# Causal attention: the third score product of a unit stands behind all turned-score products

## The chip, the cores and the metric

The kernel runs on one core of a Trainium2 chip. The metric is the device time of one launch in microseconds. The engines named here are TensorE (PE, matmuls; PEld is its weight load), VectorE (DVE), ScalarE (ACT), GpSimd (POOL) and SyncE (SP, which here only issues DMAs). Each works through its own queue of instructions in order and waits on semaphores.

## The reference

The reference is a chain of twelve small transformer layers over a state x of 2 x 128 x 256 with a context of 2 x 2048 x 256. The change is in one of them, a causal cross attention with 16 heads of width 16, in which queries come from the normalised state and keys and values are both the context as it is:

```python
x = x + _L1_xattn_ref(_layernorm(x, axis=-1), ctx_2048, ctx_2048)

scores = jnp.einsum('bhqd,bhkd->bhqk', qh, kh) / math.sqrt(hd)
causal = ki <= qi          # qi = row + (2048 - 128)
scores = jnp.where(causal[None, None], scores, MASKED_BIAS)
attn = jax.nn.softmax(scores, axis=-1)
out = jnp.einsum('bhqk,bhkd->bhqd', attn, vh)
```

Only the last 127 keys can be masked, so the mask touches the last 128 of the 2048 columns.

## The kernel before

The layer is class `Causal` (with its base `Keys`). It works on 32 units, one for each pair of batch and head. For a unit it needs a 128 x 2048 score matrix twice:

- as scores, queries on the partitions (`scores(u, n)`, L1562, n = 0 to 3, 512 keys each). They serve only to find each query's maximum. The four products alternate between PSUM banks 0 and 1, and each waits until VectorE has reduced the product two places before it (`"reduced"`, count 4u + n - 1). The last has a second small matmul for the mask (L1564). VectorE reduces each to one column (`larger`, L1691), then the four columns and a constant to the negative maximum (L1702). GpSimd splits this into two bf16 numbers and writes them into the query rows (L1497, L1498; semaphore `"shift"`).
- as turned scores, keys on the partitions (`keys_queries(u, h)`, L1573, half h of 8 chunks of 128 keys, banks 2 and 3 or 4 and 5, mask in L1575). The shift is in these products already, so ScalarE only takes the exponential of a half (L1638), and the value products (`product`, L1414, in `Keys`) contract it against the values.

Keys and queries are split into bf16 parts that stand on 96 of the partitions. The query rows have to be turned before use. `turn(t)` does two small turns: `turn_max(t - 1)` (L1551) for unit t - 1 with its shift, for which it waits on `"shift"`, and `turn_next(t + 1)` (L1548) for the scores of unit t + 1. ScalarE copies both to SBUF at once (L1645, `"turned_sb"`), which the next step begins by waiting for.

The loop `for t in range(33)` in `tensor` (L1591) is a software pipeline written out by hand. In step t, TensorE works on the scores of unit t, the turned scores of unit t - 2 and the values of unit t - 3. Every fourth step, from t = 7 on, `gather` (L1422) brings four finished units back in place in bank 7; VectorE's `normalize` (L1713) adds the masked keys' share to it (L1718, semaphore `"sums_read"`), takes the reciprocal (L1720) and writes the result (L1722). The value products of the same step wait for `"sums_read"` (L1582), since they write bank 7 again.

SP loads a unit's key rows with three DMAs (L1402, 384 KB together) into one of four slots. The load for unit u waits until half 1 of unit u - 4 is done, which is in step u - 2. Behind it goes one transfer of up to 256 KB for later layers (L1541) in steps up to t = 22. `scores(t, 0)` waits for the rows.

The order of the work is what is written in these loops. No planner is involved.

Of the kernel before, what the change touches and what calls it, by code (L numbers as in the profile page):

```python
# [86 lines left out]
class Core:  # L87
# [38 lines left out]
    def s(self, name):  # L126
        if name not in self.sems:
            self.sems[name] = self.ctx.enter_context(self.nc.semaphore(name))
        return self.sems[name]
# [34 lines left out]
class Norm:  # L164
# [13 lines left out]
    @staticmethod  # L178
    def vector(k, dve, o, n):
        for b in range(B):  # L180
            Norm.stats(k, dve, o, b)
        Norm.scaled(k, dve, o, n)
# [28 lines left out]
    @staticmethod  # L211
    def tensor(k, pe, n):
        for b in range(B):
            pe.wait_ge(k.s("norm_xn"), 2 * n + b + 1)
            last = turn_batch(k, pe, k.xn, b, 7, b * D)
        last.then_inc(k.s("norm_turned"), 1)
# [196 lines left out]
class Gated:  # L413
# [129 lines left out]
    def add_last(self, dve, o, b):  # L543
        k, n = self.k, self.LAST - 1
        dve.wait_ge(k.s("block_y"), n + 1 + b)
        at = b * BLOCKS_MOE + n - self.FIRST
        o.step(dve.scalar_tensor_tensor(k.x[:, b], k.ps[:, 6 + b, b * D:(b + 1) * D], k.cw[:, at:at + 1], k.x[:, b], ALU.mult, ALU.add))
# [895 lines left out]
class Causal(Keys):  # L1443
# [99 lines left out]
    def tensor(self, pe):  # L1543
        k, s = self.k, self.s
        def turn_next(u):
            if u == 16:
                pe.wait_ge(*self.at("queries", 3))
            return pe.matmul(k.ps[0:99, 6, P:2 * P], self.queries[:, u * P:u * P + 99], k.ident16, start=True, stop=True)  # L1548
        def turn_max(u):
            pe.wait_ge(*self.at("shift", u + 1))  # L1550
            return pe.matmul(k.ps[0:99, 6, 0:P], self.queries[:, u * P:u * P + 99], k.ident16, start=True, stop=True)  # L1551
        def turn(t):
            if t >= 1:
                last = turn_max(t - 1)
            if t < 31:
                last = turn_next(t + 1)
            last.then_inc(s("turned"), 1)
        def scores(u, n):
            if 4 * u + n >= 2:
                pe.wait_ge(*self.at("reduced", 4 * u + n - 1))  # L1560
            b = k.ps[:, n % 2, :]
            last = pe.matmul(b, self.turned[0:96, u % 2, 1], self.rows[0:96, u % 4, n * 512:(n + 1) * 512], start=True, stop=(n < 3))  # L1562
            if n == 3:
                last = pe.matmul(b[:, 384:512], k.ident16, k.neg16, start=False, stop=True)  # L1564
            last.then_inc(s("scores"), 1)
        def keys_queries(u, h):
            if u >= 1:
                pe.wait_ge(*self.at("exp", 2 * u + h - 1))
            q = self.turned[0:99, u % 2, 0]
            r = self.rows[0:99, u % 4]  # L1570
            for ch in range(8 * h, 8 * h + 8):
                out = k.ps[:, 2 + ch // 4, ch % 4 * P:ch % 4 * P + P]
                last = pe.matmul(out, r[:, ch * P:(ch + 1) * P], q, start=True, stop=(ch < 15))  # L1573
            if h == 1:
                last = pe.matmul(out, k.ident16, self.neg_t, start=False, stop=True)  # L1575
            last.then_inc(s("keys_queries"), 1)
        def product(u, h, bank=7):
            pe.wait_ge(*self.at("exp", 2 * u + h + 1))
            if h == 0 and u >= 1 and bank == 7:
                pe.wait_ge(*self.at("ot", u))  # L1580
            if h == 0 and u >= 4 and u % 4 == 0:
                pe.wait_ge(s("sums_read"), u // 4)  # L1582
            self.product(pe, u, range(8 * h, 8 * h + 8), self.pT[:, u % 2], bank)
        pe.wait_ge(*self.at("masks", 1))
        for g in range(4):
            lo = (g * MC + MC - 1) * VH
            last = pe.matmul(k.ps[:, 4 + g // 2, g % 2 * VH:g % 2 * VH + VH], k.const("drop_T"), k.vv[:, lo:lo + VH], start=True, stop=True)
        last.then_inc(s("masks"), 1)
        pe.wait_ge(*self.at("queries", 2))
        turn_next(0).then_inc(s("turned"), 1)  # L1590
        for t in range(33):  # L1591
            pe.wait_ge(*self.at("turned_sb", t + 1))
            if t < 32:
                pe.wait_ge(*self.at(f"rows{t % 4}", 48 * (t // 4 + 1)))
                scores(t, 0)
                scores(t, 1)
            if t == 2:
                pe.wait_ge(*self.at("masks", 3))
            if t >= 2:
                keys_queries(t - 2, 0)  # L1600
            if t >= 7 and t % 4 == 3:
                self.gather(pe, (t - 7) // 4)
            if t < 32:
                scores(t, 2)
            turn(t)
            if t >= 2:
                keys_queries(t - 2, 1)
            if t < 32:
                scores(t, 3)
            if t >= 3:  # L1610
                product(t - 3, 0)
                product(t - 3, 1)
        pe.wait_ge(*self.at("turned_sb", 34))
        keys_queries(31, 0)
        keys_queries(31, 1)
        product(30, 0)
        product(30, 1)
        product(31, 0, 0)
        self.gather(pe, 7, 0, 3)
        product(31, 1, 0)  # L1620
        self.gather(pe, 7, 3, 4)
# [40 lines left out]
    def vector(self, dve, o, add_last):  # L1662
        k, s = self.k, self.s
        for b in range(B):
            add_last(dve, o, b)
            Norm.stats(k, dve, o, b)
        o.step(dve.memset(k.ps[:, 7, 0:P], 0.0))
        q, rest, (hi, mid, lo) = self.temporary(0)
        for b in range(B):
            dve.wait_ge(k.s("norm_rstd"), 2 * 3 + b + 1)  # L1670
            o.step(dve.reciprocal(k.st[:, 20 + b:21 + b], k.st[:, 20 + b:21 + b]))
            to = self.temporary(b)[0]
            dve.tensor_scalar(to, k.x[:, b], Norm.moments(k)[:, b, 0:1], k.st[:, 20 + b:21 + b], ALU.subtract, ALU.mult).then_inc(k.s("norm_xn"), 1)
            dve.wait_ge(k.s("norm_xn"), 2 * 3 + b + 1)
            scaled = dve.tensor_scalar(to, to, 0.25, None, ALU.mult)
            if b == 1:
                scaled.then_inc(s("split"), 1)
                break
            o.step(scaled)
            dve.tensor_copy(hi, q).then_inc(s("split"), 1)  # L1680
            dve.wait_ge(s("split"), 1)
            o.step(dve.tensor_tensor(rest, q, hi, ALU.subtract))
            o.step(dve.tensor_copy(mid, rest))
            o.step(dve.tensor_tensor(lo, rest, mid, ALU.subtract))
            o.step(self.spread(dve.tensor_copy, 0, (hi, mid, lo), 1))
            self.spread(dve.tensor_copy, 0, (hi, mid, lo), 2).then_inc(s("queries"), 1)
        def larger(u, n):
            if n == 0 and u >= 2:
                dve.wait_ge(s("maximum"), u - 1)
            dve.wait_ge(*self.at("scores", 4 * u + n + 1))  # L1690
            dve.tensor_reduce(self.mx[:, u % 2, n:n + 1], k.ps[:, n % 2, :], AX.X, ALU.max).then_inc(s("reduced"), 1)  # L1691
        for t in range(32):
            larger(t, 0)
            larger(t, 1)
            larger(t, 2)
            if t >= 7 and t % 4 == 3:
                self.normalize(dve, o, (t - 7) // 4)
            larger(t, 3)
            dve.wait_ge(*self.at("reduced", 4 * t + 4))
            if t >= 2:  # L1700
                dve.wait_ge(*self.at("shift", t - 1))
            dve.tensor_reduce(self.nm[:, t % 2:t % 2 + 1], self.mx[:, t % 2], AX.X, ALU.max, negate=True).then_inc(s("maximum"), 1)  # L1702
        dve.wait_ge(*self.at("out", 7))
        o.step(dve.tensor_tensor(k.x[:, 0], k.x[:, 0], k.att[:, 0], ALU.add))
        Norm.stats(k, dve, o, 0)
        o.step(dve.tensor_tensor(k.x[:, 1, 0:192], k.x[:, 1, 0:192], k.att[:, 1, 0:192], ALU.add))
        self.copy_product(dve.tensor_copy, dve, 30)
        self.normalize(dve, o, 7)
        dve.wait_ge(*self.at("out", 8))
        o.step(dve.tensor_tensor(k.x[:, 1, 192:256], k.x[:, 1, 192:256], k.att[:, 1, 192:256], ALU.add))  # L1710
        Norm.stats(k, dve, o, 1)
# [1410 lines left out]
```

## Time and profile before

| what | value |
|---|---|
| median of 3 runs | 1118.49 us |
| lowest and highest run | 1118.07 and 1123.59 us |
| span of the profiled execution (the only time that its page gives) | 1121.3 us |
| PE busy in the span | 1035.9 us, 92% |
| PEld busy | 844.4 us, 75% |
| DVE busy | 698.8 us, 62% |
| ACT busy | 504.8 us, 45% |
| POOL busy | 234.3 us, 21% |
| mean granted TensorE clock | 0.974 |
| DMA | 100.37 MB, mean 90 GB/s |

Busy times are of the whole span and average over twelve layers with different limits. The causal layer's loop runs from about 252 us to 375 us, so the views of that stretch say more about the change than the table does. A timeline row gives the start, the length, the engine, the line and the operation of merged instructions; what stands in brackets is the engine's idle time just ahead and what ended it. The start times of matmuls are those at which they enter; their ends are modelled.

### The profile page before, as it was taken

What the parts mean: (1) busy time and instruction counts of PE and PEld (TensorE: products, weight loads), DVE (VectorE), ACT (ScalarE), POOL (GpSimd) and SP (SyncE); (2) the same over time, 40 slices, a digit from 0 to 9 for tenths busy, and PEclk for the clock granted to TensorE, in tenths of its full rate; (3) what the DMA queues carried; (4) which work ended last, traced back from release to release, by engine and by line L of the source; (5) the groups of instructions that cost most, each with busy time, mean ns of one, the idle gap of its engine ahead of it and who ended that gap; (6) DMA issues with size and microseconds to landing.
All of it is one profiled execution on the core that took longest, in us unless ns stands there. A gap on an engine that the chain in (4) does not pass through costs nothing.

```text
span 1121.3 us, 23186 instructions
## 1 busy us (share of the span) xinstructions
PE 1035.9 (92%) x9488; PEld 844.4 (75%) x9488; DVE 698.8 (62%) x1329; ACT 504.8 (45%) x876; POOL 234.3 (21%) x360
## 2 busy tenths in 40 slices
PE   6999999989999878999988889999999999999885
PEld 3755778865666635767676678999999999999763
DVE  3755243347777456888844767676666477777466
ACT  3242221125766436888855643343223133232374
POOL 5601048402132100000000511110100134332030
PEclk9998999997999979999999999999999999999998
DMA  9611346553664514200031100131111112200000
GB/s 388 281 68 69 140 153 218 185 147 108 176 181 115 189 39 155 105 2 2 2 109 81 38 1 1 39 114 39 57 39 39 58 57 76 67 19 11 1 2 10
DMA packets 37156, 100.37 MB, mean 90 GB/s; under 512 B 4032, under 2 KB 12608, under 8 KB 35392
## 3 DMA queue, kind: packets, MB, share of 16 engines
q1 hardware_dynamic: 33152, 87.35, 23.6%
q0 software_dynamic: 2752, 9.44, 2.5%
q10 hardware_dynamic: 1152, 2.16, 0.5%
q8 instruction: 73, 1.20, 0.5%
q14 instruction: 27, 0.22, 0.1%
HBM read 83.73 MB, written 15.20 MB: 88 GB/s over the span
## 4 chain that ended last, share of the span: by engine, by line
PE 79%; DVE 12%; ACT 4%; issue 3%; DMA 2%; POOL 1%; SPq 0%; DVEq 0%; ACTq 0%; POOLq 0%
PE ps L2251 10%; PE ps L2208 9%; PE ps L409 8%; PE ps L1414 6%; PE ps L1765 6%; PE ps L2106 4%; PE ps L2095 4%; PE ps L465 3%; PE ps L402 3%; PE ps L1756 3%; PE ps L1562 3%; PE ps L1069 2%; PE ps L1077 2%; PE ps L1573 2%; DVE st L1691 2%
## 5 line engine op out<-in xcount | busy, mean ns | idle before, releaser
L2251 PE MATMUL ps<-vv,prob 128*128 128x129 f32 x1024 | 126.5, 276 | 1.7 <-DVE xn L2438 1.7
L2251 PEld LDWEIGHTS ps<-vv,prob 128*128 128x128 f32 x1024 | 119.6, 191 | 2.5 <-ACT prob L2357 2.1
L1691 DVE TENSOR_REDUCE st<-ps 128x1 f32<-128x512 f32 x128 | 83.5, 687 | 27.5 <-PE ps L1562 21.3
L2390 DVE TENSOR_REDUCE probT<-ps 128x128 f32<-128x1024 f32 x64 | 82.6, 1290 | 21.8 <-PE ps L2208 12.9
L2357 ACT ACTIVATE prob<-prob 128x1024 f32<-128x1024 f32 x64 | 71.1, 1111 | 27.4 <-DVE prob L2402 27.4
L409 PE MATMUL ps<-xT,big 128*128 128x256 f32 x352 | 79.9, 381 | 1.1 <-ACT xT L692 0.7
L2330 ACT COPY w<-ps 128x128 f32<-128x128 f32 x32 | 8.5, 266 | 160.0 <-PE ps L2217 160.0
L2402 DVE TENSOR_TENSOR prob<-ps,probT 128x1024 f32<-128x1024 f32 x64 | 79.6, 1286 | 1.1
L1638 ACT ACTIVATE prob<-ps 128x1024 f32<-128x1024 f32 x64 | 65.7, 1028 | 28.9 <-PE ps L1573 27.2
L409 PEld LDWEIGHTS ps<-xT,big 128*128 128x128 f32 x352 | 66.3, 190 | 11.9 <-DVE prob L481 2.0
L152 POOL TENSOR_SCALAR small<-small 128x4 f32<-128x4 f32 (+1 forms) x44 | 9.9, 225 | 301.9 <-DVE small L2145 156.4
L2208 PE MATMUL ps<-big,kt 128*128 128x128 f32 x512 | 60.2, 276 | 2.3 <-DVE prob L2402 2.3
L2208 PEld LDWEIGHTS ps<-big,kt 128*128 128x128 f32 x512 | 58.5, 192 | 3.8 <-DVE prob L2402 2.2
L2208 PE MATMUL ps<-w,kt 128*128 128x128 f32 x512 | 60.0, 275 | 0.0
L2208 PEld LDWEIGHTS ps<-w,kt 128*128 128x128 f32 x512 | 58.5, 192 | 0.1
L481 DVE TENSOR_TENSOR prob<-prob,ps 128x512 f32<-128x512 f32 x22 | 15.1, 688 | 67.8 <-ACT prob L474 67.8
L1562 PE MATMUL ps<-kt,qz 96*128 96x512 bf16 x128 | 47.8, 412 | 8.0 <-DVE st L1691 5.1
L1820 ACT COPY big<-ps 128x512 f32<-128x512 f32 x80 | 45.4, 588 | 20.2 <-PE ps L1765 20.2
L2138 ACT ACTIVATE kt<-ps,w 128x512 f32<-128x512 f32 x32 | 21.8, 688 | 71.5 <-PE ps L2115 71.5
L474 ACT ACTIVATE prob<-ps 128x512 f32<-128x512 f32 x22 | 13.1, 597 | 87.1 <-PE ps L409 87.1
L153 POOL TENSOR_TENSOR small<-small,const 128x4 f32<-128x4 f32 (+1 forms) x44 | 50.9, 1158 | 3.7
L2095 PE MATMUL ps<-qz,big 128*128 128x128 f32 x384 | 47.0, 276 | 0.7 <-ACT kt L2138 0.7
(471 smaller groups left out, 2273.8 us busy)
## 6 DMA issues: line engine op xcount, KB each, us to landing
big<-blocks_in SPq DMA_DIRECT2D x22, 768.0 KB, 4.5
big<-ctxT_in SPq DMA_DIRECT2D x24, 512.0 KB, 4.0
key_parts<-w POOLq DMA_DIRECT2D x16, 384.0 KB, 5.2
kt<-key_parts SPq DMA_DIRECT2D x32, 192.0 KB, 3.3
vv<-ctx_in SPq DMA_DIRECT2D x2, 2176.0 KB, 24.3
vv<-early_values SPq DMA_DIRECT2D x4, 1088.0 KB, 12.0
kt<-ctxT_in SPq DMA_DIRECT2D x2, 2048.0 KB, 11.7
kt<-key_parts SPq DMA_DIRECT2D x32, 128.0 KB, 3.1
```

Source lines behind the costliest of these rows:

```text
L409: last = pe.matmul(out, w[:, c, lo:lo + P], xT[:, :, c, :], start=(c == 0), stop=(c == DC - 1))
L1414: last = pe.matmul(self.k.ps[g:g + 17, bank, 0:P], self.values(u, ch), pT[:, ch * P:(ch + 1) * P], start=(ch < 4), stop=(ch + 4 >= MC))
L1562: last = pe.matmul(b, self.turned[0:96, u % 2, 1], self.rows[0:96, u % 4, n * 512:(n + 1) * 512], start=True, stop=(n < 3))
L1638: act.activation(self.pT[:, u % 2, h * 1024:(h + 1) * 1024], k.bank(2 + 2 * h, 1024, 2), ACT.Exp).then_inc(s("exp"), 1)
L1691: dve.tensor_reduce(self.mx[:, u % 2, n:n + 1], k.ps[:, n % 2, :], AX.X, ALU.max).then_inc(s("reduced"), 1)
L1765: last = pe.transpose(k.ps[:, bank, ch * P:(ch + 1) * P], self.p[u % 4][:, (4 * n + ch) * P:(4 * n + ch + 1) * P], k.const("ident"))
L2095: last = pe.matmul(k.ps[:, bank, t * P:(t + 1) * P], tile[:, c, t * P:(t + 1) * P], self.ctx("wk_ctx", DC)[:, c, h * DH:(h + 1) * DH], sta ...
L2208: last = pe.matmul(k.ps[:, ch // 4, ch % 4 * P:ch % 4 * P + P], keys[:, ch * P:(ch + 1) * P], q, start=True, stop=True)
L2251: last = pe.matmul(k.ps[:, 7, 0:DH + 1], self.prob(u)[:, ch * P:ch * P + P], v, start=(ch == 0), stop=(ch == MC))
L2357: act.activation(e, e, ACT.Exp).then_inc(s("c3_exp"), 1)
L2390: dve.tensor_reduce(self.largest[:, h * P:(h + 1) * P], bank.rearrange("p (c t) -> p t c", t=P), AX.X, ALU.max).then_inc(s("c3_max"), 1)
L2402: dve.tensor_tensor(self.prob(u)[:, lo:hi].rearrange("p (c t) -> p c t", t=P), k.bank(0, hi, 5)[:, lo:hi].rearrange("p (c t) -> p c t", t= ...
```

## The change

Two moves, in the loops of `Causal.tensor` and `Causal.vector`. On TensorE the third score product of the unit goes from before the two small turns to behind the second half of turned-score products, next to the fourth. The two turns then stand directly between the two halves (with the gather, where there is one, ahead of them). On VectorE, the normalisation of every fourth step goes from behind the third reduction to ahead of it. No instruction, wait or DMA is added or removed.

```diff
@@ tensor, for t in range(33)
             if t >= 7 and t % 4 == 3:
                 self.gather(pe, (t - 7) // 4)
-            if t < 32:
-                scores(t, 2)
             turn(t)
             if t >= 2:
                 keys_queries(t - 2, 1)
             if t < 32:
+                scores(t, 2)
                 scores(t, 3)
             if t >= 3:
                 product(t - 3, 0)
@@ vector, for t in range(32)
             larger(t, 0)
             larger(t, 1)
-            larger(t, 2)
             if t >= 7 and t % 4 == 3:
                 self.normalize(dve, o, (t - 7) // 4)
+            larger(t, 2)
             larger(t, 3)
```

## Rows read from the trace of the kernel before

**Rows 1.** Busy time by stretch: stretch, length, busy us (instructions) by engine, clock, DMA share, GB/s.

```profile
252.00:268.10 16.10, 14.80 (x93) 7.67 (x93) 11.15 (x21) 7.20 (x11) 2.59 (x11) 0.50 0.20 56
...
312.40:327.50 15.10, 14.00 (x238) 10.10 (x233) 11.52 (x24) 10.30 (x17) 4.26 (x14) 1.00 0.63 178
```

**Rows 2.** Waits from 268 to 372 us: us in total, times, longest us.

```profile
PEld ps L1562 <- issue: 8.7, 28, 0.9
PEld ps L1562 <- DVE st L1691: 7.6, 21, 0.4
```

**Rows 3.** Timeline of a normal step (t = 14), start us, us, engine, line.

```profile
304.85 0.61 PE L1562 MATMUL ps<-kt,qz 96*128 96x512 bf16 x2
...
305.29 0.61 PE L1573 MATMUL ps<-qz,kt 99*128 99x128 bf16 x8
305.35 1.89 DVE L1691 TENSOR_REDUCE st<-ps 128x1 f32<-128x512 f32 x3 [0.51 <-PE ps L1562]
306.00 1.02 ACT L1638 ACTIVATE prob<-ps 128x1024 f32<-128x1024 f32 x1 [0.55 <-PE ps L1573]
...
306.09 0.39 PE L1562 MATMUL ps<-kt,qz 96*128 96x512 bf16 x1 [0.19 <-DVE st L1691]
...
306.44 0.61 PE L1573 MATMUL ps<-qz,kt 99*128 99x128 bf16 x8
...
306.94 0.38 PE L1562 MATMUL ps<-kt,qz 96*128 96x512 bf16 x1
...
307.16 0.22 PE L1564 MATMUL ps<-neg,ident 128*128 128x128 bf16 x1
...
307.31 1.07 PE L1414 MATMUL ps<-prob,vv 128*17 128x128 f32 x32
307.42 0.69 DVE L1691 TENSOR_REDUCE st<-ps 128x1 f32<-128x512 f32 x1 [0.19 <-PE ps L1564]
308.14 0.16 DVE L1702 TENSOR_REDUCE st<-st 128x1 f32<-128x5 f32 x1
...
308.31 0.60 PE L1562 MATMUL ps<-kt,qz 96*128 96x512 bf16 x2
308.37 0.19 POOL L1497 CAST probT<-st 128x1 bf16<-128x1 f32 x1 [3.00 <-DVE st L1702]
...
308.63 0.19 POOL L1498 TENSOR_TENSOR probT<-st,probT 128x1 bf16<-128x1 f32 x1
```

**Rows 4.** Timeline of the gather step that follows (t = 15).

```profile
309.20 1.02 PE L1422 MATMUL ps<-small,xn 128*128 128x17 f32 x8
...
310.07 0.38 PE L1562 MATMUL ps<-kt,qz 96*128 96x512 bf16 x1
...
311.09 0.21 DVE L1718 TENSOR_TENSOR small<-small,ps 128x68 f32<-128x68 f32 x1
...
311.45 1.07 PE L1414 MATMUL ps<-prob,vv 128*17 128x128 f32 x32
...
311.69 0.69 DVE L1691 TENSOR_REDUCE st<-ps 128x1 f32<-128x512 f32 x1
...
312.45 0.60 PE L1562 MATMUL ps<-kt,qz 96*128 96x512 bf16 x2
```

**Rows 5.** Timeline from the last step (t = 31, s0 at 368.38) into the next.

```profile
368.38 0.60 PE L1562 MATMUL ps<-kt,qz 96*128 96x512 bf16 x2
...
372.49 0.16 DVE L1702 TENSOR_REDUCE st<-st 128x1 f32<-128x5 f32 x1
...
373.10 0.19 POOL L1498 TENSOR_TENSOR probT<-st,probT 128x1 bf16<-128x1 f32 x1
...
373.35 0.12 PEld L1551 LDWEIGHTS ps<-ident,probT 128*99 128x99 bf16 x1 [0.38 <-POOL probT L1498]
```

**Rows 6.** Timeline, a load of key rows and the first score product that needs it.

```profile
284.99 1.81 SPq L1402 DMA_DIRECT2D kt<-key_parts  x3
...
290.15 0.13 PEld L1562 LDWEIGHTS ps<-kt,qz 96*128 96x128 bf16 x2 [0.74 <-issue]
```

## The prediction

> **What bounds the kernel now.** I first read the busy time by stretches [rows 1]. The changed loop is the 33-step loop of the causal layer, from about 252 us to 375 us. Its first 16 us run at a granted clock of 0.50, and from 268 us on the clock is 1.00. There TensorE is busy 14.00 of 15.10 us in four steps, VectorE 11.52 and ScalarE 10.30. TensorE leads, but about a tenth of its time looks open.
>
> The table of waits says where it is open [rows 2]. The score products wait 7.6 us for the maxima of L1691, 21 times and 0.4 us at the longest. They also stand idle "issue" for 8.7 us, 28 times. Of that, about 0.21 is a normal step's turnover; 8.7 - 28 x 0.21 leaves 2.8 us, to which I come under the loads.
>
> The timeline of one step shows the wait's mechanism [rows 3]. I count from the step's first score product at 304.85 and call the four score products s0 to s3.
> - s0 and s1 go out at 0.00 and 0.22, the eight turned-score products of half 0 at 0.44. They take 0.44.
> - VectorE's reduction of s0 starts at 0.50. Three reductions in a row take 1.89 with one at 0.69, so each follows the one before after 0.60, and the first two end at 1.20 and 1.79.
> - s2 needs the bank of s0. It starts at 1.24. TensorE was ready at 0.88, and stands for 0.36.
> - The two turns and the turned-score products of half 1 follow (from 1.59), s3 is at 2.09, its masking product at 2.31, the value products at 2.46, and the next s0 at 3.46.
>
> So 3.46 us a step, of which 0.36 is waiting. Without it TensorE alone would need 3.10. Every fourth step has eight gathering matmuls (0.87 us: 309.20 to 310.07) ahead of s2 [rows 4]. They cover the wait, and that step takes 4.14 (308.31 to 312.45).
>
> **The normal step after the change.** Nothing is added or removed: both edits move work that is already there. No DMA is issued by a moved instruction itself, but SP's next load of key rows waits for the end of half 1, which comes earlier.
>
> TensorE's new order is s0, s1, half 0, the two turns, half 1, s2, s3, mask, values.
> - Half 0 ends at 0.88, the turns take 0.12 (in rows 3, s2 to half 1 is 0.35 less the 0.22 of one score product, as s3 to its mask), half 1 with its mask 0.50 (306.44 to 306.94). s2 can go at 1.50. The reduction of s0 has long ended (1.20), so the old wait is gone.
> - s3 could go at 1.72, but it needs the bank of s1. That reduction ends at 1.79, and the step from the end of a reduction to the matmul that waited for it is 0.05 (the s0 reduction ends 1.20, s2 starts at 1.24). s3 goes at 1.85. This is what is late next: 0.13 of the 0.36 comes back here.
> - From s3 to the value products is 0.37 (306.94 to 307.31), from there to the next s0 1.00. 1.85 + 0.37 + 1.00 = 3.22.
>
> The gain is 3.455 - 3.22 = 0.235 a step. Now the other loops, which must fit in 3.22.
> - VectorE and POOL: s2's reduction starts 0.47 after its matmul (0.38 for the matmul's own length, 0.09 to start), at 1.97. That of s3 starts 0.60 later at 2.57, which is where it already starts today (307.42). The small maximum follows 0.72 later, POOL's two steps 0.23 and 0.26 after that, and the last lasts 0.19 [rows 3]. The shift is there at 3.97, and 0.05 later the turn that waits for it can load its weights: 4.02. TensorE reaches that turn at 3.22 + 0.88 = 4.10. It fits by 0.08, where before there was a margin of about 0.9.
> - s1 of the next step needs the reduction of s3: it ends 3.26, s1 is at 3.44.
> - ScalarE: the exponential of half 0 starts at 1.15 as before (306.00 in rows 3), followed by the turned copy, half 1's exponential and the product copy, which waits for the value products and now ends near 3.6. The next exponential is due at 4.37. Half 1 is now computed before ScalarE is ready for it, which costs nothing and gives nothing.
>
> A rule of the Trainium skill speaks against the 0.60. "VectorE: DVE Perf Modes", section "The DRAIN you can't avoid", says that an operation on VectorE starts only once the pipeline behind the previous one has emptied (it grants an earlier start to one that is not held). Under the strict form the s1 reduction would end 0.09 later, at 1.88, and the step be 3.31; the group of three in 1.89 disagrees with that form and agrees with the exception.
>
> **The gather step.** Gathering sits behind half 0 as now, then turns, half 1, s2 (2.38), s3 (2.60), values (2.97), next s0 at 3.97. The old step had 4.14: the value products waited for the summation of L1718, which VectorE did only after the reduction of s2 (311.09 to 311.30, matmuls at 311.45, [rows 4]). With the normalisation ahead of that reduction it runs at about 1.97 to 2.57, while half 1 is computed, and s2's reduction starts at 2.85, so it is hidden. The cost if it weren't is the 0.60 that it takes (311.09 to 311.69). Gain 0.17. The following step's turn could wait up to 0.06 for its shift, but its s3 is bound by 1.85 anyway.
>
> In the last step (t=31) the following work is a turn that waits for the shift [rows 5]: from the small maximum at 372.49 to the turn's weight load at 373.35 is 0.86. The sum for the new order puts that load at 4.97 after s0, and 373.35 - 368.38 is 4.97. Nothing is gained there.
>
> **The half clock steps.** Four steps run at clock 0.50 [rows 1]. TensorE's products take twice as long there, so reductions are never late for s2, and the s3 reduction, which the next s1 waits for, moves by up to 0.11 in one of them by my estimate (s2 at half clock lasts 0.6 and starts later). I take +0.1 us, with 0.5 either way as bounds.
>
> **The key row loads.** Three DMAs for step t+2 are issued at the end of half 1 of step t, and s0 of t+2 waits for all. Today that leaves 2 x 3.455 - 2.29 = 4.62 us; in the new order 2 x 3.22 - 1.70 = 4.74. The one slow load of [rows 6] took from 284.99 to 290.15, 5.16, and cost 0.53 (0.74 idle against 0.21). The longest such idle is 0.9 [rows 2]. Seven steps are late, 2.8 us in all as above. Those issued in a normal step gain 0.12 of slack, those issued in a gather step (4.61 against 4.81) lose 0.20. That cancels within 0.2 us; I take +0.2. Bounds: -0.8 us (seven steps gain 0.12) to +3 (the loads get slower, since the same bytes go in 7% less time: the DMA share is 0.63).
>
> **Sum.** 21 full clock normal steps x 0.235 = 4.94; 6 gather steps x 0.17 = 1.02; minus 0.1 and 0.2 for the half clock and the loads: 5.7 us. What comes behind the loop is bound by TensorE for 8 us more and then by a chain that moves as a whole. The profiled span is 1121.3 us, so 1115.6; the page gives only this span, which lies 2.8 above the median of 1118.49 and 2.3 below the highest of the three runs. What lies around the span is untouched. 1118.5 - 5.7 = 1112.8.
>
> **Rivals.**
> 1. TensorE alone binds (3.10 a step). That needs s3 not to wait for the s1 reduction. Against it: two reductions after 0.50 can't end before 1.79. Gain 21 x 0.36 + 1.0 - 0.3 = 8.3, time 1110.2. Chance 0.08.
> 2. The shift chain takes over. It has 0.08 us of margin. The step from POOL's first to second operation was 0.39 instead of 0.26 in [rows 5]; with that every time the chain is 3.16 + 0.13 = 3.29 a step and the gain 21 x 0.165 + 1.0 - 0.3 = 4.2: 1114.3. Chance 0.11.
> 3. Each reduction follows only after 0.69: 3.31 a step, gain 21 x 0.145 + 0.7 = 3.8, time 1114.7. The 1.89 speaks against it. Chance 0.04. (It is what the Trainium skill's drain rule, "VectorE: DVE Perf Modes", would give.)
> 4. Loads get 0.3 us slower by denser traffic. Seven steps lose 0.3 each and a few more become late: gain about 3, time 1115.5. Chance 0.14.
> 5. Slower than before: the row loads become the loop. Two steps last 1.70 plus the time from a load's issue to s0; they exceed 6.91 once this time is over 5.21 on average. Today two of the seven late ones exceed that by a little, and most don't. At 5.6 in the 21 steps with other transfers behind the loads, a step is 3.65 and the kernel 21 x 0.2 = 4 us slower, less the rest's gain of 1: 1121.5. Chance 0.06.
> 6. The reordering changes nothing, because the whole 0.36 turns up again before s3 or a turn: 1118. For it the s1 reduction would have to end at 2.0. Chance 0.05.
>
> **How the numbers follow.** The forecast has 0.52. A change of 0.5% (5.6 us, about what can be told from none) is just below the forecast, so its case splits: 0.33 faster, 0.19 same. With rival 1, faster is 0.41; same 0.19 + 0.11 + 0.04 + 0.14 + 0.05 = 0.53; slower 0.06. The forecast's own range is 1111.5 to 1114.0. The range that holds 8 in 10 takes in rival 1 and rivals 2 to 4: 1109.8 to 1117.0.
>
> **What would show it.** Right: normal steps of 3.22 at s0; s2 following half 1's mask without a gap; s3 0.35 after s2 and released by VectorE's L1691; value products at once in the gather steps with L1718 ahead of the third reduction; gather steps of 3.97. The third and fourth reductions start where they do now, the fourth at 2.57. Wrong: a turn (L1551) released by POOL in most steps (rival 2); s3 0.22 after s2 (rival 1); idle "issue" ahead of s0 beyond 2.8 us in total (4, 5). A step still at 3.4 or a change of the granted clock's rise at 268 us would make the prediction wrong from outside these cases.

## The result and the profile after

| | before | after |
|---|---|---|
| median of 12 runs each, taken together | 1122.32 us | 1117.02 us |
| lowest to highest | 1118.07 to 1124.73 us | 1112.45 to 1118.94 us |
| ratio of the two, 95% interval | | 0.9954, 0.9938 to 0.9970 |
| span of the profiled execution | 1121.3 us | 1110.6 us |
| PE busy | 1035.9 us | 1028.0 us (93%) |
| DVE busy | 698.8 us | 699.7 us (63%) |

The change makes the kernel 5.3 us faster where 5.7 was forecast, and yet the time is 1117.0 where 1112.8 was forecast. The difference was nearly right. The time that it was taken from was not: the three runs shown had a median of 1118.49, and twelve have one of 1122.32.

A run's time is not the span of its execution: where both are on record, the time lies 1.74 to 1.92 us above the span, 1.85 on average (after: 1112.45 and 1110.6). The profiled execution of before has only its span on record; by an estimate from these, it took about 1123.1 us, which is near the twelve-run median. The profiled execution of after is its fastest run. The spans therefore differ by 10.7 us, twice what the change is worth, and I split that below.

Busy time by stretch (stretch, length, busy us and instructions of PE, PEld, DVE, ACT and POOL, clock, DMA share, GB/s) of the kernel after answers to [rows 1]:

```profile
250.00:264.00 14.00, 12.55 (x93) 6.09 (x93) 10.81 (x20) 6.88 (x12) 2.10 (x8) 0.64 0.18 48
306.30:320.00 13.70, 13.63 (x236) 10.00 (x232) 11.50 (x24) 10.20 (x17) 4.26 (x14) 1.00 0.71 192
```

Four steps, one of them with a gather, took 15.10 us with TensorE busy for 14.00. Now they take 13.70 with 13.63, so most of the open tenth is gone. Both stretches need care. That of before also holds 0.5 us of late loads (its third step lasted 3.90) and that of after 0.1. And the modelled busy time of 13.63 covers three waits of 0.13, so the waits are read from start times. The first row shows something that the change doesn't do. Before, the clock was 0.50, the lower of its two levels, for the loop's first 16 us. In this execution it was 0.50 from 252 to 260 us and 1.00 from 261 us on, which makes the mean of 0.64.

The waits of after, 264 to 359 us (us in total, times, longest), answer to [rows 2]:

```profile
PEld ps L1562 <- issue: 9.1, 28, 1.2
PEld ps L1562 <- DVE st L1690: 5.1, 21, 0.3
```

The wait for VectorE is still there 21 times, but it is now that of s3. The idle time of TensorE's weight loader (PEld) is longer than what TensorE loses: 0.28 ahead of s3 in the rows below, where s3 goes 0.13 late. What TensorE loses is read from the start times of the timeline.

A normal step of after (t = 14), with the next s0 at its end, answers to [rows 3]. VectorE's reductions and what follows them in the file have line numbers one lower than before (L1691 is now L1690).

```profile
299.11 0.60 PE L1562 MATMUL ps<-kt,qz 96*128 96x512 bf16 x2
299.55 0.61 PE L1573 MATMUL ps<-qz,kt 99*128 99x128 bf16 x8
299.60 2.72 DVE L1690 TENSOR_REDUCE st<-ps 128x1 f32<-128x512 f32 x4 [0.30 <-PE ps L1562]
300.00 0.22 PE L1551 MATMUL ps<-ident,probT 128*99 128x128 bf16 x1
...
300.11 0.61 PE L1573 MATMUL ps<-qz,kt 99*128 99x128 bf16 x8
...
300.62 0.72 PE L1562 MATMUL ps<-kt,qz 96*128 96x512 bf16 x2
...
300.95 0.10 PEld L1562 LDWEIGHTS ps<-kt,qz 96*128 96x128 bf16 x1 [0.28 <-DVE st L1690]
...
301.18 0.22 PE L1564 MATMUL ps<-neg,ident 128*128 128x128 bf16 x1
...
301.33 1.07 PE L1414 MATMUL ps<-prob,vv 128*17 128x128 f32 x32
...
302.33 0.60 PE L1562 MATMUL ps<-kt,qz 96*128 96x512 bf16 x2
302.36 0.16 DVE L1701 TENSOR_REDUCE st<-st 128x1 f32<-128x5 f32 x1
...
302.58 0.19 POOL L1497 CAST probT<-st 128x1 bf16<-128x1 f32 x1 [2.76 <-DVE st L1701]
...
302.85 0.19 POOL L1498 TENSOR_TENSOR probT<-st,probT 128x1 bf16<-128x1 f32 x1
```

Counted from s0 at 299.11: s2 at 1.51, the mask product behind s3 at 2.07, values at 2.22, next s0 at 3.22. The last reads the whole gain: 3.22 against 3.46. VectorE's four reductions are now one group of 2.72 us, which starts at 0.49 and ends at 3.21. Its last starts at 3.21 - 0.69 = 2.52, 0.05 earlier than before.

The gather step behind it (t = 15, s0 at 302.33) answers to [rows 4]:

```profile
303.22 1.02 PE L1422 MATMUL ps<-small,xn 128*128 128x17 f32 x8
...
304.34 0.23 DVE L1717 TENSOR_TENSOR small<-small,ps 128x68 f32<-128x68 f32 x1 [0.23 <-PE ps L1422]
...
304.73 0.60 PE L1562 MATMUL ps<-kt,qz 96*128 96x512 bf16 x2
...
305.14 1.29 DVE L1690 TENSOR_REDUCE st<-ps 128x1 f32<-128x512 f32 x2
...
305.31 1.07 PE L1414 MATMUL ps<-prob,vv 128*17 128x128 f32 x32
306.31 0.61 PE L1562 MATMUL ps<-kt,qz 96*128 96x512 bf16 x2
```

It lasts 3.98, not 4.14. The summation L1717 (L1718 before) starts 2.01 after s0 and is over 0.74 before the value products that wait for it.

A late load, with the longest idle time ahead of an s0 (t = 10), answers to the second line of [rows 6]:

```profile
285.30 0.13 PEld L1562 LDWEIGHTS ps<-kt,qz 96*128 96x128 bf16 x2 [1.17 <-issue]
```

**How kernels are compared below.** Single runs of one kernel differ by up to 12 us. Most of that goes with the mean granted clock of the run. Over all 234 runs with a clock on record, with a level for each kernel and one slope for all, the time falls by 0.79 ± 0.06 us for each 0.001 of mean clock, and 1.3 us of scatter remains around it. "At equal clock" below means with that line taken off; what stands behind ± is a 95% interval. At equal clock after is 4.6 ± 0.6 us faster than before (22 and 98 runs). These figures put runs of several chips together, which matters once below. The profiled spans' 10.7 us split so: 1.9 us up to the first s0 of the loop, 2.2 in the loop's steps with a low clock, 5.5 from t = 4 to t = 31, and 1.1 behind the loop. Only the 5.5 is the change's: after and after_again, the same code, differ by 1.8 us up to the first s0 and by 2.4 behind the loop.

### The profile page after: what moved, and what is told of

It reads as the page before. It is cut to its first block, busy times and chain, and to the rows that moved or that the text cites. A ratio compares the mean times of both kernels' runs of the same rounds, so it can differ in the third digit from the quotient of the medians.

```text
span 1110.6 us, 23186 instructions
## 1 busy us (share of the span) xinstructions
PE 1028.0 (93%) x9488; PEld 842.0 (76%) x9488; DVE 699.7 (63%) x1329; ACT 503.8 (45%) x876; POOL 234.3 (21%) x360
## 4 chain that ended last, share of the span: by engine, by line
PE 80%; DVE 11%; ACT 4%; issue 2%; DMA 2%; POOL 1%; SPq 0%; ACTq 0%; DVEq 0%; POOLq 0%
PE ps L2250 11%; PE ps L2207 9%; PE ps L409 8%; PE ps L1764 6%; PE ps L1414 6%; PE ps L2105 4%; PE ps L2094 4%; PE ps L465 3%; PE ps L1755 3%; PE ps L1562 3%; PE ps L402 3%; PE ps L1573 3%; PE ps L1077 2%; PE ps L1069 2%; PE ps L278 1%
## 5 line engine op out<-in xcount | busy, mean ns | idle before, releaser
L1690 DVE TENSOR_REDUCE st<-ps 128x1 f32<-128x512 f32 x128 | 82.6, 686 | 17.7 <-PE ps L1562 15.2
L1562 PE MATMUL ps<-kt,qz 96*128 96x512 bf16 x128 | 43.3, 404 | 4.5 <-issue 2.7
```

## The experiments

The kernels ran in four groups, each beside runs of the kernel before on the same chip, so ratios are against a median of 1122.86 (pe_only, dve_only, pool_extra), 1121.73 (quarter, quarter_late, turns_late, after_again), 1123.10 (the four with one load) or 1123.15 (the two act_load). "Late" is the idle time "issue" ahead of s0 less 0.21 for each time, over 26 to 28 full-clock steps, as the prediction counted it (in the three kernels with "quarter" in their name s3 has such a turnover too, and 54 times are taken off). Where an experiment adds or removes lines of code, the line numbers in its rows are shifted by as many.

| kernel | median, us | ratio to before (95%) | against after at equal clock, us | normal / gather step | late, us |
|---|---|---|---|---|---|
| before | see above | 1 | +4.6 ± 0.6 | 3.46 / 4.14 | 2.8 |
| after_again | 1113.74 | 0.9952 (0.9920 to 0.9984) | (same kernel) | 3.22 / 3.98 | 5.0 (after: 3.2) |
| pe_only | 1119.90 | 0.9989 (0.9970 to 1.0007) | +2.9 ± 1.0 | 3.22 / 4.76 to 4.78 | 3.2 |
| dve_only | 1119.63 | 0.9976 (0.9950 to 1.0001) | +3.8 ± 1.0 | 3.46 / 3.96 | 3.3 |
| turns_late | 1113.71 | 0.9936 (0.9910 to 0.9962) | -1.2 ± 1.0 | 3.22 / 3.95 | 4.0 |
| quarter | 1119.15 | 0.9974 (0.9947 to 1.0000) | +1.1 ± 1.0 | 3.33 / 4.21 | 2.0 |
| quarter_late | 1117.96 | 0.9959 (0.9938 to 0.9979) | +0.1 ± 1.0 | 3.32 / 4.19 | 2.1 |
| pool_extra | 1119.05 | 0.9964 (0.9940 to 0.9988) | +1.7 ± 1.0 | 3.39 / 3.98 | 3.1 |
| loads_alone | 1118.81, one run | | | 3.22 / 3.98 | 4.2 |
| one_load | 1123.33 | 1.0008 (0.9990 to 1.0026) | +4.1 ± 1.0 | 3.22 / 3.98 | 0.6 |
| one_load_before | 1128.59 | 1.0044 (1.0026 to 1.0062) | +9.8 ± 1.1 | 3.46 / 4.14 | 1.1 |
| one_load_turns | 1123.06 | 0.9997 (0.9977 to 1.0018) | +3.6 ± 1.0 | 3.22 / 3.95 | 0.1 |
| one_load_quarter | 1126.28 | 1.0033 (1.0015 to 1.0051) | +7.4 ± 1.0 | 3.32 / 4.19 | 0.5 |
| act_load | 1113.16 | 0.9917 (0.9884 to 0.9950) | -2.6 ± 1.2 | 3.22 / 3.98 | 1.2 |
| act_load_turns | 1115.26 | 0.9935 (0.9908 to 0.9961) | -2.9 ± 1.1 | 3.22 / 3.95 | 0.7 |

**The two halves of the change.** pe_only is after with VectorE's normalisation back in its old place, dve_only is before with only VectorE's edit.

```diff
 pe_only, vector, against after
             larger(t, 1)
+            larger(t, 2)
             if t >= 7 and t % 4 == 3:
                 self.normalize(dve, o, (t - 7) // 4)
-            larger(t, 2)
```

> The changed kernel with VectorE's normalisation back behind the third reduction. My theory: normal steps stay at 3.22 us, but in a gather step the value products wait for the first addition of the normalisation, which now stands behind the reduction of s2 (s2 at 2.38, its reduction from 2.85 to 3.54): value products at about 3.7 instead of 2.97 after s0, gather step about 4.7 instead of 3.98, seven of them: about 5 us slower than the changed kernel, so about as fast as the kernel before. Rival (the addition doesn't hold the products): gather step 3.98 and the same time as the changed kernel.

> The kernel before with only VectorE's normalisation moved ahead of the third reduction. Theory: normal steps stay 3.46 with 0.36 waiting ahead of s2; gather steps lose only the 0.11 that the value products waited, 4.14 to about 4.03: 0.8 us faster than before in all, which can't be told from none by the time. Rival (half of the gain is this edit's): 2 us or more faster, gather steps under 3.9.

The gather step of pe_only, s0 at 305.40:

```profile
307.78 0.59 PE L1562 MATMUL ps<-kt,qz 96*128 96x512 bf16 x2
...
308.20 0.69 DVE L1690 TENSOR_REDUCE st<-ps 128x1 f32<-128x512 f32 x1 [1.03 <-PE ps L1562]
...
308.81 0.22 DVE L1717 TENSOR_TENSOR small<-small,ps 128x68 f32<-128x68 f32 x1
...
309.17 1.07 PE L1414 MATMUL ps<-prob,vv 128*17 128x128 f32 x32 [0.73 <-DVE small L1717]
...
310.17 0.60 PE L1562 MATMUL ps<-kt,qz 96*128 96x512 bf16 x2
```

VectorE stands idle for 1.03 us until s2 comes, reduces it, and only then sums. The value products wait 0.73 for that, and the step is 4.77 in place of 3.98. Six such steps are 4.7 us, the prediction's "cost if it weren't" hidden (0.60) and a little more. At equal clock pe_only is only 1.8 ± 0.9 us faster than before; 4.94 for the normal steps less 6 x 0.64 for the gather steps, which are now longer than before's 4.14, is 1.1. dve_only has steps of 3.46 with s2 waiting as before (308.46 against s0 at 307.22, 1.24), shown by its timeline:

```profile
307.22 0.60 PE L1562 MATMUL ps<-kt,qz 96*128 96x512 bf16 x2
...
308.46 0.39 PE L1562 MATMUL ps<-kt,qz 96*128 96x512 bf16 x1 [0.19 <-DVE st L1691]
```

Its gather steps take 3.96, where 4.03 was expected, so they gain 0.18 and not 0.11. It is worth 0.8 ± 0.9 us, which 6 x 0.18 = 1.1 fits. So the parts aren't a sum: TensorE's edit needs VectorE's, or it loses most of its gain in the gather steps.

**Is s3's wait the bound, and can it be filled?** Three kernels move work into or out of the 0.13 us. turns_late does half 1 ahead of the two turns. quarter puts four chunks of value products (eight matmuls) between s2 and s3. quarter_late does both.

```diff
 turns_late, tensor
-            turn(t)
             if t >= 2:
                 keys_queries(t - 2, 1)
+            turn(t)
 quarter, tensor
                 scores(t, 2)
+            if t >= 3:
+                product(t - 3, 0, end=4)
+            if t < 32:
                 scores(t, 3)
             if t >= 3:
-                product(t - 3, 0)
+                product(t - 3, 0, first=4)
```

> The changed kernel with the two turns behind the second half of turned-score products, nothing else. Theory: the normal step is bound by s3 waiting for the s1 reduction, so it stays 3.22 and the time doesn't change (within 0.2 per cent of the changed kernel). Rival (the shift chain is the bound): some 1 us faster.

> The changed kernel with the first quarter of the value products (4 of 16 chunks, 0.25 us) between s2 and s3. Theory: TensorE works instead of waiting 0.13 for the s1 reduction; s3 goes at about 2.0 instead of 1.85 without a wait, the fourth reduction still starts at 2.57, and the step is 3.10 to 3.16 (bound by TensorE, or by the shift chain of 3.16): 1 to 2.5 us faster than the changed kernel. Rival (each change between the product kinds costs TensorE 0.09, the difference between 0.15 from the mask to the value products and 0.06 from a turned-score mask to a score product): step 3.19 to 3.25, no gain.

> As the quarter kernel, and the two small turns stand behind the second half instead of between the halves, so that the shift chain has 0.5 us more margin. Theory: step 3.10 with TensorE as the only bound, 2.5 us faster than the changed kernel. Rival (ScalarE's copy of the turns or the kind changes bind): 3.2.

A normal step of quarter:

```profile
309.47 0.60 PE L1562 MATMUL ps<-kt,qz 96*128 96x512 bf16 x2
...
310.98 0.38 PE L1562 MATMUL ps<-kt,qz 96*128 96x512 bf16 x1
...
311.29 0.41 PE L1414 MATMUL ps<-prob,vv 128*17 128x128 f32 x8
...
311.64 0.39 PE L1562 MATMUL ps<-kt,qz 96*128 96x512 bf16 x1
...
311.86 0.22 PE L1564 MATMUL ps<-neg,ident 128*128 128x128 bf16 x1
...
312.01 0.85 PE L1414 MATMUL ps<-prob,vv 128*17 128x128 f32 x24
```

No product waits for VectorE any more, and still the step is 3.33, not 3.10. From s2 to the values is 0.31 where s2 to a score product is 0.22: 0.09 more. From the eight value matmuls to s3 is 0.35, from the other 24 to the next s0 0.79, and from all 32 in one group 1.00. An estimate that fits all three is 0.027 a matmul and 0.13 for going back to a score product. So splitting the group adds two crossings, of 0.09 and 0.13, where the wait that they fill was 0.13: 3.10 + 0.22 = 3.32 for a normal step. A gather step, which has no wait to fill, should be 3.98 + 0.22 = 4.20, and is 4.21. The expected 3.10 to 3.16 and the rival's 3.19 to 3.25 were both too short, and quarter_late with 3.32 missed its 3.10 and its 3.2 the same way. The rival of a step of 3.10, TensorE alone, can't be had by this edit. Over the whole kernel quarter loses less (1.1 ± 1.0) than 21 x 0.11 + 6 x 0.23 = 3.7, and its loads are late by 2.0 instead of about 4.1, to which I come below. turns_late doesn't shorten the normal step, and a gather step by 0.03. Its -1.2 ± 1.0 us has no explanation in its steps, and I draw nothing from it.

**How near is the shift chain?** pool_extra has GpSimd's first small copy (L1497) done twice.

```diff
             o.step(pool.tensor_copy(hi, nm))
+            o.step(pool.tensor_copy(hi, nm))
             pool.tensor_tensor(lo, nm, hi, ALU.subtract).then_inc(s("shift"), 1)
```

> The changed kernel with GpSimd's copy of the maximum done twice, one after the other, which puts about 0.26 us into the chain from the maximum to the turn and changes no value. Theory: the shift chain has 0.08 us of margin at a step of 3.22, so the turn L1551 is now released by GpSimd in each normal step and the step is 3.16 + 0.26 = 3.42: about 21 x 0.2 = 4 us slower than the changed kernel. Rival (the chain has much margin, as in the kernel before): no change, step 3.22.

Its timeline, s0 at 312.17 and the next at 315.56:

```profile
312.17 0.61 PE L1563 MATMUL ps<-kt,qz 96*128 96x512 bf16 x2
...
312.80 0.19 POOL L1498 CAST probT<-st 128x1 bf16<-128x1 f32 x1
...
313.07 0.19 POOL L1499 TENSOR_TENSOR probT<-st,probT 128x1 bf16<-128x1 f32 x1
...
313.31 0.12 PEld L1552 LDWEIGHTS ps<-ident,probT 128*99 128x99 bf16 x1 [0.26 <-POOL probT L1499]
...
315.56 0.60 PE L1563 MATMUL ps<-kt,qz 96*128 96x512 bf16 x2
```

The turn is now released by GpSimd, 15 times in the loop, and the step is 3.39. The copy adds 0.25 to the chain (0.27 and 0.25 from one operation to the next), and the step grows by 0.17, so the chain had 0.08 us to spare, as predicted. The whole kernel lost 1.7 ± 1.0 us rather than 21 x 0.17 = 3.6. Behind a gather step or a late load the chain starts with a reserve and the step is often 3.22. In the trace, t = 4 to t = 31 took 97.71 us, where after and after_again took 94.75 and 96.60, so 2.0 us more than their mean: the steps lose 3.1, late time taken off, and the loads are late by about 1 us less than in the mean of the kernels with the shorter step.

**The loads.** The late time is the same in before, pe_only, dve_only, pool_extra and after within 0.5, but 5.0 in after_again and 4.0 in turns_late. Over the kernels with steps of 3.46 its mean is 3.0 and over those with steps of 3.22 in nearly all places (after, after_again, turns_late, loads_alone) 4.1. I had bounded the change of this term by -0.8 and +3 and taken +0.2. The two quarter kernels, with steps in between, have 2.0 and 2.1, so late time isn't a smooth function of the step.

loads_alone asks whether it is the transfers behind the row loads that make them late. It sends those from the ninth on only after the loop.

```diff
-            if 3 <= u < 3 + len(later):
+            if 3 <= u < 11:
                 to, source, loaded = later[u - 3]
                 sp.dma_start(to, source).then_inc(k.s(loaded), 16)
+        for to, source, loaded in later[8:]:
+            sp.dma_start(to, source).then_inc(k.s(loaded), 16)
```

> The changed kernel with the 14 later-layer transfers of the mask and of the next weights (steps 10 to 22) issued behind the whole loop instead of one behind each load of key rows. Theory: late first products come from the key row loads sharing the DMA queues with these transfers, so from step 12 on no s0 is late (0.21 idle each), and the loop gets shorter by about 2 us; what follows the loop may get longer, which is not of interest here. Rival (key row loads are late by themselves): some 1 to 2 us of excess idle ahead of s0 stay in these steps.

The late s0s are still there, at t = 21, 23 and 25, with no transfer for later layers under way. That at t = 23:

```profile
336.98 0.13 PEld L1564 LDWEIGHTS ps<-kt,qz 96*128 96x128 bf16 x2 [1.42 <-issue]
```

The issues of its row loads, median us to landing, differ by one DMA. First in 330.5 to 334.5 us, whose rows that late s0 needs, then in 334.5 to 338 us, whose s0 isn't late:

```profile
kt<-key_parts SPq DMA_DIRECT2D x1, 192.0 KB, 3.4
kt<-key_parts SPq DMA_DIRECT2D x1, 128.0 KB, 3.6
kt<-key_parts SPq DMA_DIRECT2D x1, 64.0 KB, 4.7
```

```profile
kt<-key_parts SPq DMA_DIRECT2D x1, 64.0 KB, 2.6
```

The smallest DMA is the last of three, and it takes 2.6 us in one step and 4.7 in another. The first of the two windows has one more transfer, on a queue that the view calls instruction, and the second has none (packets, MB, share of the DMA engines):

```profile
q8 instruction: 1, 0.02, 2.0%
```

I can't rule it out as the cause. In after, after_again and loads_alone such a transfer falls between the load's issue and each of the 13 s0s that were late by more than 0.3 us, but also between issue and s0 in more than half of the other steps. The three for the late s0 went out from 331.04 on, the third some 1.2 us later (1.81 us for the issue of three). 332.2 + 4.7 is 336.9, and s0's weights are loaded at 336.98: it is this DMA that it waited for. Two possible remedies follow: one DMA instead of three, or an earlier start for the third.

one_load makes it one DMA of 384 KB. The three DMAs differ in how many of the split parts they bring, so six parts instead of three are stored in DRAM, by three stores in place of one, ahead of the loop. The copies that lay out the query parts (`spread`) follow the new order of rows; they are not in the cut below.

```diff
-            pool.dma_start(...scratch[b * DC + c]..., part).then_inc(...)
+            for lo, a in ((0, 3), (3, 2), (5, 1)):
+                pool.dma_start(...scratch[b * DC + c]...[:, lo:lo + a, ...], part[:, 0:a]).then_inc(...)
...
-        for lo, parts in ((0, 3), (48, 2), (80, 1)):
-            sp.dma_start(slot[lo:lo + 16 * parts, :], src[0:parts, ...]...).then_inc(...)
+        sp.dma_start(slot[0:96, :], src[:, h:h + 16, :]...).then_inc(...)
```

> The changed kernel, with a unit's key rows loaded by one DMA of 96 rows instead of three of 48, 32 and 16. For that the parts are stored six times a block instead of three (the same rows as before, repeated), far ahead of the loop, and the query parts stand in the order of the new rows. Theory: what makes a first score product late is that the third DMA is issued 1.2 us after the first and lands up to 4.7 us later; with one DMA it lands over 1 us sooner than it did, no s0 of the loop is late (excess idle under 0.3 us instead of 3 to 5), and the kernel is 3 to 4 us faster than the changed one, unless the added stores cost something earlier. Rival (a load of 384 KB is late by its size or by the memory): excess idle stays over 2 us.

> The kernel before with the same one DMA for a unit's key rows. Theory: steps of 3.46 and 4.14 without late ones, about 3 us faster than before; the difference to the changed kernel with one load is then the 5.9 us of the score steps alone (21 x 0.235 + 6 x 0.17), more than the 4.8 measured with three loads, since there the shorter steps have more late loads. Rival (the missing 1 us has nothing to do with the loads): the difference stays at 4.8.

> One load, and the two small turns behind the second half of turned-score products. Theory: steps stay 3.22 (bound by the reduction of s1), gather steps 3.96 instead of 3.98; time as the changed kernel with one load within 0.5 us. Rival: faster by 1 us or more.

> One load, turns behind the second half, and a quarter of the value products between s2 and s3. Theory: with three loads the step of this order was 3.32, 0.10 longer than the changed kernel's, since each crossing between value and score products costs TensorE time; it stays 3.32 here, 2 to 3 us slower than the changed kernel with one load. Rival (its 3.32 came from the loads): 3.10 to 3.2.

The late time falls to between 0.1 and 1.1 us, and the kernel is no faster. The other two turned out as expected: one_load_turns is 0.5 ± 1.1 us faster than one_load, and one_load_quarter has steps of 3.32 and is 3.3 ± 1.1 slower. The price of one_load itself is in the stretch from 180 to 240 us, first in after, then in one_load:

```profile
180.00:240.00 60.00, 59.06 (x274) 51.56 (x273) 17.20 (x33) 10.59 (x15) 24.22 (x26) 1.00 0.64 199
```

```profile
180.00:240.00 60.00, 57.75 (x265) 49.47 (x264) 16.98 (x33) 11.70 (x15) 42.84 (x51) 1.00 0.73 244
```

GpSimd is busy for 42.84 us instead of 24.22 and the DMAs move 244 GB/s instead of 199, and the loop starts 8 to 13 us later in the trace than in the mean of the kernels with three loads. As a product these kernels are misses. As a pair they are a clean test, since both carry the same price: at equal clock one_load is 5.7 ± 1.2 us faster than one_load_before, with 0.6 and 1.1 us of late time. The step lengths alone give 4.94 + 1.02 = 5.96 by the prediction's terms. In the two traces t = 4 to t = 31 took 92.08 and 98.73 us; the 0.6 of late time (0.56 against 1.14) taken off, 6.1 are left. So almost without late loads the change is worth what its steps say. That it is worth less with them is not shown: 4.6 ± 0.6 is 1.1 ± 1.3 below 5.7, and after_again is 5.2 ± 0.9 faster at equal clock than before on its own chip.

act_load takes the other way: ScalarE's queue issues the third DMA, in step u - 2 like the others, ahead of its second exponential.

```diff
 sync, for units from 4 on
-            self.load_keys(sp, u)
+            self.load_keys(sp, u, ((0, 3), (48, 2), (80, 1))[0:3 if u < 4 else 2])
 scalar, exp(u, h)
             act.wait_ge(*self.at("keys_queries", 2 * u + h + 1))
+            if h == 1 and u < 28:
+                self.load_keys(act, u + 4, ((80, 1),))
             act.activation(...Exp).then_inc(s("exp"), 1)
```

> The changed kernel; of the three DMAs of a unit's key rows the third (16 rows, 64 KB) is issued by ScalarE's queue just before it starts the exponential of half 1, from unit 4 on. No bytes are added and no store. It goes out about 2.4 us after the step's s0 instead of 2.9. Theory: the lateness of s0 comes from how late the third DMA is issued, so excess idle falls from 3 to 5 us to 1 to 2 us and the kernel is about 2 us faster than the changed one; the issue costs ScalarE some 0.35 us a step, which its 0.7 us of slack covers. Rival (ScalarE becomes late for the next half 0 or the turned copy): step over 3.3 and no gain.

> The same with the two small turns behind the second half. Theory: step 3.22 as bound by the s1 reduction, time within 1 us of the first of the two. Rival: the turned copy, which ScalarE does before its issue, comes too late here and costs 0.1 a step.

A step of act_load, s0 at 309.12 and the next at 312.34 (SPq and ACTq are the issues of DMAs):

```profile
309.12 0.60 PE L1562 MATMUL ps<-kt,qz 96*128 96x512 bf16 x2
...
310.86 1.18 SPq L1402 DMA_DIRECT2D kt<-key_parts  x2
310.86 0.31 ACTq L1402 DMA_DIRECT2D kt<-key_parts  x1
...
311.44 1.04 ACT L1639 ACTIVATE prob<-ps 128x1024 f32<-128x1024 f32 x1
...
312.34 0.61 PE L1562 MATMUL ps<-kt,qz 96*128 96x512 bf16 x2
```

The third DMA goes out with the first, 1.7 us after s0 and not at the expected 2.4. In this step that is some 1.2 us earlier. Step length is unchanged, and late time falls from about 4.1 to 1.2. act_load is faster than before: 0.9917 of it, interval 0.9884 to 0.9950. How much of that it has over after is not settled. The -2.6 ± 1.2 us of the table would fit the 2.9 of late time, but it compares runs on different chips, and at equal clock the before runs beside act_load are 1.1 us faster than those of the other groups. Against those of its own group act_load is 6.3 ± 1.3 us faster, where after_again against those of its own is 5.2 ± 0.9, and that leaves 1.1 ± 1.6. With turns_late's edit on top nothing is added that can be told.

> The changed kernel again, beside the others of this group on one chip. Theory: ratio to the kernel before 0.9949 (5.7 of 1123 us), step 3.22; the level of both differs from run to run by some us with the granted clock at the loop's start and elsewhere. Rival (only 3 us of gain): ratio 0.9973.

after_again has a lower median than after (1113.74 and 1117.02) for the same code; the level of a median of a few runs is worth just this little. Its ratio, 0.9952, is what was expected.

## Why the prediction was right and wrong

- **What bounds the loop** was right. TensorE's wait for the s0 reduction held 0.36 us of each normal step, and it went: s2 follows half 1 without a wait, and only the 0.13 ahead of s3 is left.
- **The normal step** was right: 3.22 forecast, 3.22 measured. s2 was forecast at 1.50 (1.51), values at 2.22 (2.22). s3 waits for the s1 reduction, released by VectorE 21 times. The mask product at 2.07 puts s3 at 1.85, as forecast. The fourth reduction starts at 2.52 (forecast 2.57) and the shift is there at 3.93 (3.97).
- **The gather step** was right: 3.97 forecast, 3.98 measured. pe_only confirms the term behind it.
- **Rival 1, TensorE alone at 3.10**: no. **Rival 3, a reduction only every 0.69**: no. Four reductions in 2.72 us with one at 0.69 make (2.72 - 0.69) / 3 = 0.68 between starts on average, but that holds a pause until s2 comes. The pairs without one, as in the gather step above, take 1.29 and so start 0.60 apart. The strict form of the Trainium skill's drain rule ("VectorE: DVE Perf Modes", section "The DRAIN you can't avoid") isn't borne out; the earlier start that the same section grants an operation that is not held is.
- **Rival 2, the shift chain**: not the case in after, but the margin of 0.08 us stands, as pool_extra shows. **Rival 6, nothing gained**: no, 0.13 of the 0.36 came back ahead of s3 and no more.
- **The loads** (part of rival 4): the term was probably mis-sized. I took +0.2 us, on the ground that more slack in normal steps and less in gather steps cancel. The mean of the late time over kernels of either step length says +1.1, though one and the same code has 3.2 and 5.0; the times can't tell the two apart (5.7 ± 1.2 almost without late loads, 4.6 ± 0.6 with them). The lateness doesn't need the transfers for later layers, as rival 4 had it: loads_alone, one run, has it without them. In the one step looked at in detail it is in the last of the three DMAs. Rival 5 was far off.
- **The half clock steps** cost 0.1 us, as forecast, but not in the way forecast. The trace of before can't tell, since its clock there was another than that of after. But one_load_before and dve_only, with the old order on TensorE, had about the mean clock of after and after_again over t = 0 to t = 3 (0.63 to 0.66 in all four). They took 13.82 and 13.87 us, and after and after_again 13.96 and 13.95. Behind the 0.1 are larger shifts that nearly cancel: t = 1 and t = 2 became 0.2 and 0.4 longer and t = 3 0.5 shorter. The size was luck.
- **The sum** inside the profiled runs comes out: 5.96 for the steps less 0.4 for later loads (3.2 against 2.8) is 5.56, and t = 4 to t = 31 got 5.5 us shorter.
- **The base was the failed step.** The prediction said that the profiled span "lies 2.8 above the median of 1118.49" and then took 5.7 off 1118.5. The span is not the time: some 1.85 us lie around it, so the profiled run was at about 1123.1, 4.6 above that median. And the median of three was low: two of the three runs are among the three fastest of the twelve. A sum made in the rows of one execution was taken off another's level. From 1123.1 or from the twelve-run median, 5.7 us less is 1117.4 or 1116.6, where 1117.02 was measured. The range, 1109.8 to 1117.0, was built around the wrong level with room for the mechanism but none for the base, whose own three runs spread over 5.5 us. That the difference came out at 5.3 for 5.7 is in part luck too: its interval is 3.4 to 7.0 us, and at equal clock it is 4.6 ± 0.6.

Not settled: why the third DMA's landing is 4.7 us in some steps and 2.6 in others, and why mostly the same steps (t = 10, 21, 23 and 25) are late in before, after, after_again and loads_alone. That late loads hold the difference between 5.96 and 4.6 rests on a mean difference of 1.1 us against a spread of 3.2 to 5.0 in one and the same kernel, and is not shown. That act_load has less late time is read from one trace; that it is faster than after is not clear of the noise between chips.

## What to carry to other kernels

When a wait is removed, go through every chain that must fit in the new period and write its margin beside it; here that gave the new step within 0.01 us and named the next two limits (0.13 of s3's wait, 0.08 of the shift chain). Move the consumer on the other engine together with the work, since half of such a change can lose most of it (1.8 of 4.6 us were left in pe_only). Before a difference is turned into a time, ask how the profiled run stands in the distribution of runs and what lies around its span, and give the level its own width in the range. Compare two variants on the same chip, or each with the base kernel's runs on its own.

## What was not expected of the hardware

- Changing between value products (fp32 operands, 17 columns) and score products (bf16, 512 columns) costs TensorE 0.09 us on the way to the value products and, by the estimate above, 0.13 on the way back. Splitting a group of matmuls to fill a gap of 0.13 was a loss for that reason.
- A DMA of 64 KB landed in 2.6 us in one step of loads_alone and in 4.7 in another, with its two larger companions in flight and, in the slower case, one small transfer on an instruction queue.
- In the steps shown SP needs 1.81 us for the issue of three such DMAs and 1.18 for two, some 0.6 each; on ScalarE's queue one took 0.31. With the third issued there, late time was 1.2 us in place of 3.2 and 5.0.
- The clock at the start of the loop differs between executions (0.50 in 252 to 268 us of before, 0.64 in 250 to 264 us of after), and most of the difference between runs of one kernel goes with their mean clock: 0.79 us for each 0.001, after which 1.3 of 2.7 us of scatter are left.
